# Expert gates transposed and multiplied by the second bias: from fp32 to three stacked bf16 parts

## The chip, the cores and the metric

One core of one Trainium2 chip runs the kernel. The metric is the device time of one execution in microseconds, as the median of several runs.

## What is computed

A layer of two parts works on `x` of 8 batches x 512 tokens x 128 features. The first part is a gated delta-rule attention in chunks of 128 tokens, with a layer norm ahead of it. The second part, which the change touches, is a layer norm and a mixture of 8 experts over all tokens:

```python
probs = softmax(x @ Wr + br)                    # 8 experts
gate = probs * keep                             # the experts up to a summed probability of 0.8
h = relu(einsum('bth,ehf->betf', x, W1) + b1)   # F = 512
y = einsum('betf,efh->beth', h, W2) + b2
out = x + einsum('bte,beth->bth', gate, y)
```

The share of the second bias in this is `gate @ b2`: for each token, 8 gates times an 8 x 128 matrix.

## The kernel before

The 8 batches stand in two halves (`h` = 0, 1) of four batches, and the 512 tokens of a batch in four chunks (`n` = 0 to 3) of 128. A group (n, h) is 4 tiles of 128 tokens x 128 features. There are 8 groups, and the kernel has 8 stages, called slots, one for each group's experts. In a slot, three groups are worked on at once: the experts of one group, the back half of the attention of the next (`back_at`), and the front half of the attention of the one after that (`front_at`). The last slot has experts only.

A slot has 32 units `u` (8 experts x 4 blocks of the hidden layer). The order within each engine is written out by hand, unit by unit, and every engine works through its own list in order, with semaphores between engines. In unit `u`:

- TensorE makes the up product of the unit (`up`, L1433: 3 matmuls of 512 columns), a quarter of an expert's down product, five units behind (`down`, L1420: 12 matmuls of 128 columns), and then the pieces of attention and router that tables set at this unit.
- ScalarE evicts the up product twice through Relu, as fp32 (`hf`, L614) and as fp16 (L618).
- VectorE first adds a tile of an expert's output, weighted by its gate, to the result (`gather`, L1058, nine units behind), then does its attention pieces, then takes the low fp16 half of the hidden layer (L1077, called "the low half of unit u" below), and then the router pieces that the tables set at this unit.
- GpSimd adds a carried term (L409), copies keys (L401) and makes log decays (L393) for the next group, and then solves a triangular system in 62 short steps (L435, L437), all from SBUF to SBUF.

The router is a list of numbered pieces (`prep_at`), and tables say in which unit each stands:

```python
BIASES = {12: (22,), 14: (24,), 16: (26,)}
ROUTER_AT = {0: (11, 12), 1: (13,), 2: (14,), ..., 7: (18, 19), 8: (20, 21), **BIASES}
ROUTER_FIRST = {..., 5: (18, 19), 6: (20, 21), **BIASES}
```

Piece 20 makes the gates on VectorE (L1034), piece 21 a scaled copy (L1037). Piece 22 transposes the gates on TensorE (L1405: 4 fp32 transposes of 128 x 8) and ScalarE evicts them (L602). Piece 24 multiplies them by `b2` (L1410: 4 fp32 matmuls with 8 rows of weights, 128 columns; each is two passes, so that the trace has 8). Piece 26 adds the product to the result on VectorE (L1042).

Around the units in question, a slot with attention has these pieces on its path: in unit 10 TensorE makes the product `T` (L1300), VectorE masks it to `Tn` (L864, after the gather of the unit and ahead of the low half), in unit 11 TensorE uses `Tn` (L1320), and VectorE adds the result to `X` (L871). In unit 13 TensorE starts the down product of the third expert, which waits until the four gathers of the first expert, the last of them that of unit 12, have emptied its bank.

Ahead of the slots stands a prologue: VectorE takes the statistics of all tokens (`statistics`, `moments`) and makes the attention products of group (0, 0) (L842), a mask (`Tn`, L1152) and `XT` (L1155); TensorE waits for them with its first transposes (L1287). The small weights, `b2` among them, come by DMA, issued by ScalarE (L461).

Of the kernel before, what the change touches and what calls it, by code (L numbers as in the profile page):

```python
# [23 lines left out]
P = 128  # L24
TILES = 4
# [11 lines left out]
RSQRT_SEED = float(0x5F3759DF)  # L37
PIECES = 4

ALU = mybir.AluOpType  # L40
# [4 lines left out]
BF16 = mybir.dt.bfloat16  # L45
# [4 lines left out]
def preln_layer(nc, x_in, W_write, W_read, W_alpha, W_beta, A_log, dt_bias, Wr, br, W1, b1, W2, b2, out):  # L50
    B, T, D = x_in.shape
# [12 lines left out]
    with ctx:  # L64
# [23 lines left out]
        br_bc = sb("br_bc", [P, E])  # L88
        b2_sb = sb("b2_sb", [E, D])
        b1r = sb("b1r", [E * FB, P])  # L90
# [71 lines left out]
        gates = [sb(f"gates{h}", [P, TILES, E]) for h in range(H)]  # L162
        gT = [sb("gT", [E, TILES, P])] * H

# [3 lines left out]
        def gq(bk):  # L168
# [38 lines left out]
        m = {k: sem("moe_" + k) for k in  # L207
             ("link", "xn", "xnT_ps", "xhi", "xlo", "lg_ps", "lg", "e", "gate", "gT_ps", "gT", "b2_ps", "acc0",
              "up_ps", "hf", "hhi", "hlo", "dn_ps", "acc", "stored")}
# [50 lines left out]

        BIASES = {12: (22,), 14: (24,), 16: (26,)}
        ROUTER_AT = {0: (11, 12), 1: (13,), 2: (14,), 3: (15,), 5: (16,), 6: (17,), 7: (18, 19), 8: (20, 21), **BIASES}
# [192 lines left out]
        def _(act):  # L455

            small = [(wwf[:, :], W_write), (wof[:, :], W_read), (b2_sb[:, :], b2),
                     (b1r[:, :], b1.rearrange("e (c p) -> (e c) p", p=P))]
# [133 lines left out]
            def prep_at(u, n, h):  # L592

                if u == 5:
                    act.wait_ge(m["xnT_ps"], done(n, h))
                    act.activation(xp[h][:, 0, :, :], tl(PREP), ACT.Copy, scale=X_SCALE).then_inc(m["xhi"], 1)  # L596
                if u == 10:
                    act.wait_ge(m["lg"], done(n, h))
                    act.activation(pe_[:, :, :], lg[:, :, :], ACT.Exp).then_inc(m["e"], 1)
                if u == 22:  # L600
                    act.wait_ge(m["gT_ps"], done(n, h))
                    act.activation(gT[h][:, :, :], bank[PREP][0:E, :].rearrange("p (t c) -> p t c", t=TILES),  # L602
                                   ACT.Copy).then_inc(m["gT"], 1)
# [98 lines left out]
        def _(dve):  # L702
# [123 lines left out]
            def weight_small():  # L826
# [8 lines left out]
                                         ALU.subtract).then_inc(small_scaled, 1)  # L835

            def att_products(n, h, bk):
                a = att[h]
# [95 lines left out]
            def prep_at(u, n, h):  # L934
# [100 lines left out]
                if u == 21:  # L1035
                    dve.wait_ge(m["gate"], done(n, h))
                    mlink(dve.tensor_scalar(gates[h][:, :, :], gate[h][:, :, :], wmax[:, 1:2], None, ALU.mult))  # L1037
                if u == 26:
                    prior()
# [55 lines left out]
            for h in range(H):  # L1095
                dve.nop().then_inc(att[h]["x1"], 1)
            dve.memset(wmax[:, :], 0.0).then_inc(scale_ready, 1)
            statistics(0)
            moments(0)
# [14 lines left out]
            statistics(3)  # L1114
            moments(1)

            dve.wait_ge(zero_done, 1 + H + H)
# [67 lines left out]
        def _(pe):  # L1185
# [201 lines left out]
            def prep_at(u, n, h):  # L1387
# [13 lines left out]
                if u == 22:  # L1401

                    pe.wait_ge(m["gate"], done(n, h))
                    for i in range(TILES):
                        ins = pe.transpose(bank[PREP][0:E, i * P:(i + 1) * P], gate[h][:, i, :], ident[:, :])  # L1405
                    ins.then_inc(m["gT_ps"], 1)
                if u == 24:
                    pe.wait_ge(m["gT"], done(n, h))
                    for i in range(TILES):
                        ins = pe.matmul(tl(PREP)[:, i, :], gT[h][:, i, :], b2_sb[:, :], start=True, stop=True)  # L1410
                    ins.then_inc(m["b2_ps"], 1)
# [150 lines left out]
```

## Time and profile before

| what | us |
|---|---|
| median of 3 runs (lowest to highest) | 564.6 (564.43 to 564.69) |
| the profiled execution, its own time | 566.99 |
| its span in the trace | 565.3 |
| TensorE busy with matmuls | 513.6 |
| VectorE busy | 419.6 |
| ScalarE busy | 424.2 |
| GpSimd busy | 205.9 |

The page of the profile adds up what each engine does over the whole span. The chain of waits goes back from the last instruction to what released it, and so shows what set the time in each stretch. The timeline lists an engine's instructions in order of time; behind an instruction, in brackets, stands how long the engine was idle before it and what released it. An instruction's time starts while the one before it still drains, so that the step from one start to the next can be shorter than the duration.

### The profile page before, as it was taken

Reading aid. Unit: us, or ns where it says so; the run is one execution under the profiler, and the core shown is the slowest. Engines: PE = TensorE matmul, PEld = TensorE weight load, DVE = VectorE, ACT = ScalarE, POOL = GpSimd, SP = SyncE. Lnnn points to the kernel's source line nnn. Section 1 sums busy time; section 2 is a strip of 40 time slices with the busy share of each in tenths; the row PEclk is TensorE's granted clock in tenths of the full one; section 3 lists DMA queues with packets and bytes.
Section 4 is the critical chain, followed back from the end, with each engine's and each line's share of the span. In section 5 each row is a group of like instructions: output and inputs, shape, how many; then the busy total and the mean of one; then the engine's idle time right before and its main releaser. Section 6 shows DMA issues by size and latency. Waiting matters only on the chain.

```text
span 565.3 us, 13673 instructions
## 1 busy us (share of the span) xinstructions
PE 513.6 (91%) x5115; PEld 400.5 (71%) x5115; DVE 419.6 (74%) x1191; ACT 424.2 (75%) x787; POOL 205.9 (36%) x496
## 2 busy tenths in 40 slices
PE   6967978997999899998999799989999899989996
PEld 5857965785688567875788578866787578756775
DVE  5766577788786968777776878686877786778675
ACT  1575549877786689677976798668967797679894
POOL 6028320287048800882068503880088100000000
PEclk8798797999999999999999999999999999999999
DMA  7810000100020001000020002000100000000000
GB/s 220 240 47 1 11 0 1 43 2 1 10 63 1 2 12 43 20 3 10 6 57 1 10 3 63 1 3 10 43 20 2 11 1 20 2 1 2 20 1 20
DMA packets 25201, 14.53 MB, mean 26 GB/s; under 512 B 9608, under 2 KB 23216, under 8 KB 25136
## 3 DMA queue, kind: packets, MB, share of 16 engines
q1 hardware_dynamic: 24784, 13.52, 9.2%
q8 instruction: 40, 0.66, 0.5%
q14 instruction: 25, 0.20, 0.1%
q10 hardware_dynamic: 352, 0.15, 0.1%
HBM read 10.65 MB, written 3.02 MB: 24 GB/s over the span
## 4 chain that ended last, share of the span: by engine, by line
PE 72%; DVE 15%; ACT 7%; issue 4%; DMA 1%; DVEq 0%; ACTq 0%
PE bank L1433 23%; PE bank L1420 22%; DVE hp L1077 6%; PE bank L1300 3%; ACT hp L618 3%; ACT w1f L614 2%; PE bank L1320 2%; PE bank L1338 2%; PE bank L1410 2%; PE bank L1241 1%; PE bank L1214 1%; PE bank L1341 1%; PE bank L1259 1%; PE bank L1322 1%; PE bank L1330 1%
## 5 line engine op out<-in xcount | busy, mean ns | idle before, releaser
L1077 DVE TENSOR_TENSOR hp<-w1f,hp 128x512 f16<-128x512 f32 x256 | 179.0, 699 | 90.1 <-ACT hp L618 89.4
L1420 PEld LDWEIGHTS bank<-w2p,hp 128*128 128x128 f16 x3072 | 192.4, 98 | 71.3 <-issue 10.7
L614 ACT ACTIVATE w1f<-bank,b1s 128x512 f32<-128x512 f32 x256 | 177.6, 694 | 66.1 <-PE bank L1433 59.9
L1420 PE MATMUL bank<-w2p,hp 128*128 128x128 f16 x3072 | 213.5, 219 | 8.1 <-DVE x_all L1058 8.1
L1433 PE MATMUL bank<-xp,w1p 128*128 128x512 f16 x768 | 209.6, 382 | 5.2 <-ACT hp L618 5.1
L618 ACT ACTIVATE hp<-bank,b1s 128x512 f16<-128x512 f32 x256 | 177.0, 691 | 0.0
L1433 PEld LDWEIGHTS bank<-xp,w1p 128*128 128x128 f16 x768 | 67.8, 98 | 43.4 <-ACT hp L618 6.5
L437 POOL TENSOR_TENSOR Yb<-Yb,Yt 128x120 f32<-128x120 f32 (+14 forms) x210 | 85.0, 405 | 16.5
L1058 DVE SCALAR_TENSOR_TENSOR x_all<-bank,gates,x_all 128x128 f32<-128x128 f32 x256 | 87.5, 344 | 3.5 <-PE bank L1420 1.8
L435 POOL TENSOR_TENSOR Yt<-Zb,Yb 128x120 f32<-128x120 f32 (+14 forms) x210 | 83.1, 396 | 16.5
L409 POOL TENSOR_TENSOR x_all<-Qs,x_all 128x512 f32<-128x512 f32 x6 | 7.7, 1282 | 158.2 <-ACT Qs L516 158.2
L1300 PE MATMUL bank<-X,LT 128*128 128x128 f32 x160 | 23.2, 289 | 2.3 <-DVE X L871 1.6
L864 DVE TENSOR_TENSOR Tn<-bank,join 128x512 f32<-128x512 f32 x20 | 13.8, 688 | 12.0 <-PE bank L1300 11.9
L1300 PEld LDWEIGHTS bank<-X,LT 128*128 128x128 f32 x160 | 20.1, 198 | 3.3 <-DVE X L871 2.4
L435 POOL TENSOR_TENSOR Yt<-Zb,unit 128x128 f32<-128x128 f32 x7 | 3.0, 422 | 45.6 <-DMA Zb<-lt_blocks 45.6
L596 ACT ACTIVATE xp<-bank 128x512 f16<-128x512 f32 x8 | 4.8, 597 | 19.1 <-PE bank L1392 19.1
L1392 PE MATMUL bank<-ident,rk 128*128 128x128 f32 x32 | 5.2, 285 | 13.7 <-DVE rk L978 13.7
L546 ACT ACTIVATE XT<-bank 128x512 f32<-128x512 f32 x12 | 7.1, 596 | 12.6 <-PE bank L1306 12.6
L486 ACT ACTIVATE x_all<-x_all,sc_nmr,sc_one 128x128 f32<-128x128 f32 x32 | 16.3, 517 | 0.0
L1214 PE MATMUL bank<-ident 128*128 128x128 f32 x96 | 14.6, 321 | 1.6 <-POOL ident L349 1.6
L1214 PEld LDWEIGHTS bank<-ident 128*128 128x128 f32 x96 | 14.1, 236 | 1.6 <-POOL ident L349 1.6
L871 DVE TENSOR_TENSOR X<-bank,X 128x512 f32<-128x512 f32 x12 | 8.3, 692 | 8.0 <-PE bank L1320 8.0
(210 smaller groups left out, 574.5 us busy)
## 6 DMA issues: line engine op xcount, KB each, us to landing
Zb<-lt_blocks SPq DMA_DIRECT2D x7, 512.0 KB, 4.4
x_all<-in_L_attn_out_dram SPq DMA_DIRECT2D x4, 512.0 KB, 5.6
w1f<-in_L_ffn_W_dram SPq DMA_DIRECT2D x1, 2048.0 KB, 10.7
w2f<-in_L_ffn_W_dram SPq DMA_DIRECT2D x8, 256.0 KB, 6.9
out_dram<-x_all SPq DMA_DIRECT2D x8, 256.0 KB, 2.3
lt_blocks<-LT SPq DMA_DIRECT2D x28, 16.0 KB, 1.5
x_blocks<-Yb SPq DMA_DIRECT2D x7, 64.0 KB, 1.5
XTD<-x_blocks SPq DMA_DIRECT2D x28, 16.0 KB, 1.7
```

Of the source, the lines that this page charges most:

```text
L435: slink(pool.tensor_tensor(Yt[:, :, lo:W], Zb[:, j, lo:W].unsqueeze(1).to_broadcast([P, COLS, W - lo]), y[:, :, j:j + 1].to_broadcast([P, ...
L437: slink(pool.tensor_tensor(Yb[:, :, lo:W], y[:, :, lo:W], Yt[:, :, lo:W], ALU.subtract))
L486: act.activation(xg(n, h)[:, i, :], xg(n, h)[:, i, :], ACT.Identity, scale=col(sc["one"], n, h, i), bias=col(sc["nmr"], n, h, i)).then_inc ...
L614: act.activation(hf[u % 2], bank[UP[u % 2]][:, :], ACT.Relu, bias=b1s[:, e, c:c + 1], scale=H_SCALE).then_inc(m["hf"], 1)
L618: act.activation(hp[e % 2][:, 0, c, :], bank[UP[u % 2]][:, :], ACT.Relu, bias=b1s[:, e, c:c + 1], scale=H_SCALE).then_inc(m["hhi"], 1)
L864: dve.tensor_tensor(Tn[h][:, :, :], tl(bk[0]), join[:, k, :].unsqueeze(1).to_broadcast([P, TILES, P]), ALU.mult).then_inc(a["Tn"], 1)
L1058: ins = dve.scalar_tensor_tensor(xg(n, h)[:, i, :], tl(DOWN[e % 2])[:, i, :], gates[h][:, i, e:e + 1], xg(n, h)[:, i, :], ALU.mult, ALU.add)
L1077: dve.tensor_tensor(hp[e % 2][:, 1, c, :], hf[u % 2], hp[e % 2][:, 0, c, :], ALU.subtract).then_inc(m["hlo"], 1)
L1214: pe.matmul(bank[b][:, 3 * P:4 * P], ident[:, :], ident[:, :], start=True, stop=True)
L1300: ins = pe.matmul(tl(bk[0])[:, i, :], LT[h][:, i, :], X[h][:, i, :], start=True, stop=True)
L1420: ins = pe.matmul(tl(DOWN[e % 2])[:, i, :], hp[e % 2][:, a, c, i * P:(i + 1) * P], w2p[:, w, e, c, :], start=(c == 0 and j == 0), stop=(c ...
L1433: ins = pe.matmul(bank[UP[u % 2]][:, :], w1p[:, w, e, c * P:(c + 1) * P], xp[h][:, a, :, :].rearrange("p t c -> p (t c)"), start=(j == 0), ...
```

## The change

The gates of a tile are taken apart into three bf16 parts (the rounded value, the rounded rest, and the rest of that). They are written into a tile `gx` of 96 columns: each of the three parts stands in the three blocks of 32 columns, 8 columns for a part, and 8 columns of each block stay zero. `b2` is loaded twelve times over into 96 rows and taken apart once, in the prologue, so that the rows of block k hold its part k. The product of the transposed `gx` with this stack sums all nine products of parts. Two router pieces, 27 and 28, in units 9 and 10 make `gx` with four VectorE instructions. The transposes become plain bf16 matmuls by a bf16 identity, with 96 columns of weights, and the bias product becomes 4 bf16 matmuls with 96 rows of weights.

```diff
-        b2_sb = sb("b2_sb", [E, D])
+        b2x = sb("b2x", [STACK, D])
+        b2r = sb("b2r", [STACK, D])
+        b2p = sb("b2p", [STACK, D], BF16)
...
-        gT = [sb("gT", [E, TILES, P])] * H
+        gx = sb("gx", [P, TILES, STACK], BF16)
+        gr = sb("gr", [P, TILES, E])
+        gT = [sb("gT", [STACK, TILES, P], BF16)] * H
...
-        BIASES = {12: (22,), 14: (24,), 16: (26,)}
+        BIASES = {9: (27,), 10: (28,), 12: (22,), 14: (24,), 16: (26,)}
...
-            small = [(wwf[:, :], W_write), (wof[:, :], W_read), (b2_sb[:, :], b2),
+            small = [(wwf[:, :], W_write), (wof[:, :], W_read), (b2x[:, :], b2.unsqueeze(0).to_broadcast([STACK // E, E, D])),
...
-                    act.activation(gT[h][:, :, :], bank[PREP][0:E, :].rearrange("p (t c) -> p t c", t=TILES),
+                    act.activation(gT[h][:, :, :], bank[PREP][0:STACK, :].rearrange("p (t c) -> p t c", t=TILES),
...
+            def bias_rows():
+                dve.wait_ge(small_landed, 16 * NSMALL)
+                link(dve.tensor_copy(b2p[:, :], b2x[:, :]))
+                link(dve.tensor_tensor(b2r[:, :], b2x[:, :], b2p[:, :], ALU.subtract))
+                link(dve.tensor_copy(b2p[32:64, :], b2r[32:64, :]))
+                link(dve.tensor_copy(b2p[64:96, :], b2r[64:96, :]))
+                dve.tensor_tensor(b2p[64:96, :], b2r[64:96, :], b2p[64:96, :], ALU.subtract).then_inc(m["b2_split"], 1)
+            gparts = gx[:, :, :].rearrange("p t (k a e) -> p t k a e", k=PARTS, e=E)
+            over = lambda t: t.unsqueeze(2).to_broadcast([P, TILES, PARTS, E])
...
+                if u == 27:
+                    dve.wait_ge(m["gate"], done(n, h))
+                    mlink(dve.tensor_copy(gparts[:, :, :, 0, :], over(gate[h][:, :, :])))
+                    prior()
+                    mlink(dve.tensor_tensor(gr[:, :, :], gate[h][:, :, :], gparts[:, :, 0, 0, :], ALU.subtract))
+                if u == 28:
+                    prior()
+                    mlink(dve.tensor_copy(gparts[:, :, :, 1, :], over(gr[:, :, :])))
+                    prior()
+                    dve.tensor_tensor(gparts[:, :, :, 2, :], over(gr[:, :, :]), gparts[:, :, :, 1, :], ALU.subtract).then_inc(m["gx"], 1)
...
+            link(dve.memset(gx[:, :, :], 0.0))
             statistics(0)
...
             moments(1)
+            bias_rows()
...
-                    pe.wait_ge(m["gate"], done(n, h))
+                    pe.wait_ge(m["gx"], done(n, h))
                     for i in range(TILES):
-                        ins = pe.transpose(bank[PREP][0:E, i * P:(i + 1) * P], gate[h][:, i, :], ident[:, :])
+                        ins = pe.matmul(bank[PREP][0:STACK, i * P:(i + 1) * P], gx[:, i, :], ident_b[:, :], start=True, stop=True)
...
                     pe.wait_ge(m["gT"], done(n, h))
+                    pe.wait_ge(m["b2_split"], 1)
                     for i in range(TILES):
-                        ins = pe.matmul(tl(PREP)[:, i, :], gT[h][:, i, :], b2_sb[:, :], start=True, stop=True)
+                        ins = pe.matmul(tl(PREP)[:, i, :], gT[h][:, i, :], b2p[:, :], start=True, stop=True)
```

## Rows read from the trace of the kernel before

**Rows 1.** The page's chain that ended last: shares of the span by engine.

```profile
PE 72%; DVE 15%; ACT 7%; issue 4%; DMA 1%; DVEq 0%; ACTq 0%
```

**Rows 2.** Chain of waits in the second slot: start us, us, what.

```profile
149.08 0.82 PE bank L1433 x3
...
168.86 1.10 PE bank L1320 x8
...
171.28 0.44 PE bank L1405 x4
...
172.37 0.67 PE bank L1420 x12
...
176.68 1.08 PE bank L1410 x8
177.77 0.75 PE bank L1433 x3
...
186.05 0.66 PE bank L1433 x3
```

**Rows 3.** Chain of waits in slots 1, 6, 7 and 8.

```profile
109.04 1.08 PE bank L1410 x8
...
414.62 0.95 PE bank L1320 x8
...
473.17 0.95 PE bank L1320 x8
...
533.00 1.08 PE bank L1410 x8
```

**Rows 4.** Timeline of VectorE in the second slot, units 8 to 12.

```profile
165.25 0.60 DVE L1034 TENSOR_TENSOR gate<-pr,k 128x32 f32<-128x32 f32 x1
165.88 0.95 DVE L1037 TENSOR_SCALAR gates<-gate,wmax 128x32 f32<-128x32 f32 x1
...
167.21 0.68 DVE L1077 TENSOR_TENSOR hp<-w1f,hp 128x512 f16<-128x512 f32 x1
167.81 0.35 DVE L1058 SCALAR_TENSOR_TENSOR x_all<-bank,gates,x_all 128x128 f32<-128x128 f32 x1
168.07 0.68 DVE L864 TENSOR_TENSOR Tn<-bank,join 128x512 f32<-128x512 f32 x1
168.67 0.68 DVE L1077 TENSOR_TENSOR hp<-w1f,hp 128x512 f16<-128x512 f32 x1
...
170.00 0.69 DVE L871 TENSOR_TENSOR X<-bank,X 128x512 f32<-128x512 f32 x1 [0.39 <-PE bank L1320]
...
171.21 0.35 DVE L1058 SCALAR_TENSOR_TENSOR x_all<-bank,gates,x_all 128x128 f32<-128x128 f32 x1
```

**Rows 5.** Timeline of GpSimd in the same stretch.

```profile
164.67 1.13 POOL L401 COPY wkx<-rkT_all 128x516 f32<-128x516 f32 x1
165.77 1.03 POOL L393 TENSOR_TENSOR ldU<-upto,sc_ld 128x512 f32<-128x512 f32 x1
...
167.24 0.97 POOL L437 TENSOR_TENSOR Yb<-unit,Yt 128x128 f32<-128x128 f32 x1
168.28 0.39 POOL L435 TENSOR_TENSOR Yt<-Zb,Yb 128x120 f32<-128x120 f32 x1
```

**Rows 6.** Tile gate: duration ns min/median/max, first and last start us.

```profile
L1034 DVE TENSOR_TENSOR gate<-pr,k x8: 182/499/604, 94.8 to 525.6; 128x32 f32<-128x32 f32 x8
```

**Rows 7.** Timeline of VectorE in slots 6 and 7, unit 10.

```profile
413.34 0.69 DVE L864 TENSOR_TENSOR Tn<-bank,join 128x512 f32<-128x512 f32 x1
...
471.89 0.69 DVE L864 TENSOR_TENSOR Tn<-bank,join 128x512 f32<-128x512 f32 x1 [0.35 <-PE bank L1300]
```

**Rows 8.** Timeline of VectorE in the prologue.

```profile
26.67 1.12 DVE L842 SCALAR_TENSOR_TENSOR LT<-bank,sc_beta,dec 128x128 f32<-128x128 f32 x4 [0.54 <-ACT dec L527]
...
29.09 0.69 DVE L1155 TENSOR_TENSOR XT<-Tn,ident 128x512 f32<-128x512 f32 x1
```

**Rows 9.** Timeline of TensorE in the prologue.

```profile
11.97 2.14 PE L1192 MATMUL bank<-ident,rk 128*128 128x128 f32 x8 [3.30 <-DVE rk L750]
...
30.57 0.60 PE L1287 MATMUL bank<-ident,XT 128*128 128x128 f32 x4
```

More of the change, by code:

```diff
@@ L38 @@
 PIECES = 4
+PARTS = 3
+STACK = 32 * PARTS
 ALU = mybir.AluOpType
@@ L207, in preln_layer @@
         m = {k: sem("moe_" + k) for k in
-             ("link", "xn", "xnT_ps", "xhi", "xlo", "lg_ps", "lg", "e", "gate", "gT_ps", "gT", "b2_ps", "acc0",
+             ("link", "xn", "xnT_ps", "xhi", "xlo", "lg_ps", "lg", "e", "gate", "gx", "b2_split", "gT_ps", "gT", "b2_ps", "acc0",
               "up_ps", "hf", "hhi", "hlo", "dn_ps", "acc", "stored")}
```

## The prediction

> **What bounds the kernel now.** I read the chain that ended last first. TensorE holds 72% of it [rows 1], so an edit on TensorE can count in full, but only in stretches where the chain stays on TensorE. The chain in order of time shows which these are. In the second slot it stays on TensorE without a break from 149.08 to 186.71, when the up product at 186.05 ends [rows 2]; units 9 to 14 lie inside. Both pieces that the change makes cheaper stand in this stretch as steps of the chain: the four transposes take 0.44 us and the bias product 1.08 us [rows 2]. The same 1.08 us stands in the chain of all eight slots, the first at 109.04 and the last at 533.00 [rows 3]. So what TensorE saves here is worth its full time, unless something else makes TensorE wait in the same slot.
>
> The second thing to see is such a wait. The step of L1320 in unit 11 takes 1.10 us in slot 2 [rows 2], but 0.95 us in slots 6 and 7 [rows 3]. VectorE's timeline says why: `Tn` (L864) starts at 168.07 and takes 0.68 us, so it ends at 168.75 [rows 4], and TensorE starts L1320 at 168.86 [rows 2]. TensorE already waits about 0.15 us there for VectorE. The new VectorE piece 27 stands right ahead of that, between the low half of unit 9, which starts at 167.21, and the gather at 167.81 [rows 4].
>
> **What TensorE saves.** The transposes go from 4 fp32 steps in 0.44 us to 4 bf16 matmuls of 128 columns. The down product has 12 fp16 matmuls of this size in 0.67 us, 0.056 us each [rows 2], so four cost 0.22 us. No row has 16-bit weights of 96 columns; the bounds are 0.22 us and, if nothing is saved, 0.44 us. It is nearest to the 128-column row, and I take 0.25: saved 0.19 us.
>
> A rule speaks against this. The Trainium skill, "TensorE: Matmul & The Clock Gate", section "Weight-path perf modes", says that the fast weight load is used only for 16-bit or narrower weights of exactly 128 columns, and the same page prices an ordinary load at columns / 1.2 ns, an estimate of 80 ns for 96 columns. Four transposes would then take 0.32 us, and the sum below would be some 0.6 us smaller over eight slots.
>
> The bias product's eight passes take 1.08 us where eight fp32 passes of the same 128 columns take 0.95 us (L1320 in slot 6) [rows 2, 3], and the up product behind it takes 0.75 us instead of 0.66 [rows 2]. So the 8-row weights cost 0.13 us in front and 0.09 us behind. The new product has four passes at 0.056, that is 0.22 us. Whether 96 rows keep the edges no row shows: 0 or 0.22 us. Ninety-six rows are nearer to the full 128, which show no edge, than to 8, and I take 0: saved 1.08 + 0.09 - 0.22 = 0.95 us.
>
> Together 0.19 + 0.95 = 1.14 us a slot, 9.1 us in eight. Bounds: with no saving on the transposes and with edges kept, 0.73 us a slot, 5.8 us; with neither loss, 1.17 us, 9.4 us.
>
> **What VectorE adds in the slots.** Piece 27 is a copy of 96 elements and a difference of 32, piece 28 a copy and a difference of 96 each. A 32-element operation costs 0.18 us undisturbed (the least of L1034) [rows 6], one of 128 elements 0.35 us [rows 4]; I take 0.25 for 96. Undisturbed, each piece costs 0.4 to 0.5 us.
>
> In slot 2 they are not undisturbed. The gate operation took 0.60 us instead of 0.18 and ended at 165.85 [rows 4, 6], just when GpSimd's L401 ended (164.67 + 1.13 = 165.80) [rows 5]. The next, L1037, took 0.95 us and ended at 166.83, with L393 (165.77 + 1.03 = 166.80). In return L437, issued at 167.24 just behind the low half of unit 9, took 0.97 us [rows 5]. So small VectorE operations within SBUF and GpSimd's operations here run one after the other. Piece 27 meets just this: at 167.81 GpSimd has L437 under way, until 168.21. The copy then ends at about 168.28, GpSimd's next operation of 0.39 us [rows 5] goes first, and the difference ends near 168.72. Its drain overlaps the gather by some 0.08, so the gather starts near 168.64 instead of 167.81: piece 27 costs 0.85 us. Bounds: 0.4 with no turn lost, and 1.55 if the two operations wait as long as the two gate operations did (0.60 + 0.95).
>
> `Tn` ends 0.85 us later, and TensorE has no slack there, so it loses 0.85 us. Behind `Tn` on VectorE stand the low half of unit 10, piece 28 and `X`. Piece 28 meets the same solve and costs the same 0.85 us; before `X`, VectorE was idle 0.39 us [rows 4]. VectorE is free of its gather near 169.61, now 1.7 us later, at 171.31, so `X` starts 1.31 us late. The gather of unit 12 (171.21 for 0.35) [rows 4] then ends at about 172.87. TensorE's down product in unit 13 waits for that gather; it started at 172.37 [rows 2], and now comes at 172.37 + 0.85 - 0.19 = 173.03. It just fits, and I charge 0.1 us for the close call. TensorE's transposes, with `gx` ready near 171.3, come at 171.28 + 0.85 and do not wait. Together 0.95 us a slot in slots 2 to 5, which repeat this pattern: 3.8 us.
>
> In slot 6 the solve runs too, but `Tn` ends at 414.03 [rows 7] and TensorE takes it at 414.62 [rows 3], so 0.59 us is free: `Tn` costs 0.25 us, at most 0.95 with what comes behind; I take 0.6. In slot 7 GpSimd's solves are over. Piece 27 costs 0.4 us, of which VectorE's idle 0.35 us ahead of `Tn` takes most [rows 7], and `Tn` then has a slack of 473.17 - 472.58 = 0.59 us [rows 3, 7]: nothing. Slot 8 has no attention behind the two pieces and no solve: nothing. In slot 1 there is no solve yet, and the two pieces stand ahead of the front half's products rather than of `Tn`: 0.1 us. Sum of the waits: 3.8 + 0.6 + 0.1 = 4.5 us.
>
> **What costs nothing.** The splitting of `b2` in the prologue is five operations, about 1.2 us by the durations above, ahead of L842. VectorE was idle 0.54 us there [rows 8], so `XT` ends near 29.78 + 0.66 = 30.44, and TensorE uses it at 30.57 [rows 8, 9]: covered, by 0.1 us. Without this cover it would cost 0.66 us, once. The wider load of `b2` and the clearing of `gx` lie in the start. TensorE sits idle 3.30 us there for VectorE's `rk` [rows 9], so a load that lands up to that much later moves nothing. ScalarE's eviction has the same 512 elements a partition as before. The new waits of TensorE, for `gx` and for the split bias, hold the whole list of TensorE behind them, but are long fulfilled when it arrives.
>
> **Sum.** 9.1 - 4.5 = 4.6 us off the profiled execution's own 566.99 (span 565.3), 562.4. That execution stands 2.4 us above the median 564.6; off the median the forecast is 560.0 us, 0.8% faster. A change of 0.2%, 1.1 us, is about what can be told from none here.
>
> **Rivals.**
>
> *VectorE's pieces cost only their own time.* The low half of unit 10 began at 168.67 [rows 4], just as GpSimd's L435 ended (168.28 + 0.39) [rows 5], and lost nothing, so a turn can fall well. Against it speak L1034 and L1037. Slots 2 to 5 then lose 0.4 us each, the rest nothing: 9.1 - 1.6 = 7.5 us, 557.1 us. Chance 0.2.
>
> *VectorE becomes the bound (slower).* If each piece costs 1.55 us in the five slots with a solve, `Tn` is 1.55 us late. `X` starts at 169.61 + 3.1 = 172.71, 2.7 us late, and the gather of unit 12 ends at 174.27, while TensorE comes at 172.37 + 1.55 - 0.19 = 173.73. It loses 2.1 us in each of slots 2 to 5 and 0.35 less, 1.75, in slot 6: 8.4 + 1.75 + 0.1 - 9.1 = 1.15 us slower, 565.8 us. It decides from 1.87 us a slot on, where the waits eat the 9.1 us. For it: L1037 did wait 0.95 us [rows 4]. Against: the operations that it met were 1.0 us long, those of the solve 0.4 us [rows 5]. Chance 0.12.
>
> *One pass is not that cheap (no change).* If a bf16 matmul with 96-wide weights or rows costs what an fp32 transpose costs, 0.11 us, and the edges stay, a slot saves 1.08 + 0.09 - 0.44 - 0.22 = 0.51 us, 4.1 us in all, against 4.5 us of waits: 565.0 us. Only the missing row speaks for it. Chance 0.13.
>
> **How the numbers follow.** The forecast has a chance of 0.55, with its own range of 558 to 562.5 (waits of piece 27 between 0.6 and 1.1 us, savings between 1.0 and 1.17 us a slot). Faster by over 0.2%: the forecast, the first rival, less a small part for a poor outcome of the forecast, 0.73. Within 0.2%: the third rival and that small part, 0.15. Slower: the second, 0.12. The range to hold 8 in 10 reaches from 556.8 (highest saving 9.4, least waits 1.6) to 564.0 (least saving 5.8 with waits of 5.2).
>
> **What would show it.** L1405 should fall to about 0.25 us for four and L1410 to 0.22, with the up product behind it at 0.65. L1320 in slots 2 to 5 should start about 0.8 us after TensorE is ready, with VectorE's `Tn` as what ends the wait, and its step in the chain be near 1.9 us; in slots 6 and 7 it should wait little. The four new operations should take 0.35 to 0.6 us while the solve runs and 0.18 to 0.25 us in slots 7 and 8. The prediction is wrong if L1320 does not wait longer, if the down product of unit 13 waits for its gather by more than 0.3 us, or if the transposes stay above 0.35 us.

## The result, and the profile after

The changed kernel takes 560.76 us (median of 20 runs, 557.58 to 566.84), the kernel before beside it 564.65 us: a ratio of 0.9924, 95% interval 0.9907 to 0.9940. It is 0.7% faster by the medians and 0.8% by the ratio; forecast were 560.0 us and 0.8%. The ratio leaves out one slow run of the changed kernel, that of 566.84 us. The profiled execution of the changed kernel took 560.64 us, its span is 558.9 us.

In the page's chain that ended last, shares of the span by engine, TensorE has fallen from 72% [rows 1]; VectorE and ScalarE have gained.

```profile
PE 63%; DVE 20%; ACT 10%; issue 5%; DMA 1%; DVEq 0%; ACTq 0%
```

The lines of the code have moved: the up product is L1464, the down product L1451, the transposes L1435, the bias product L1441, the step that uses `Tn` L1350, `Tn` itself L882, the gather L1086. The chain of waits of the changed kernel in slot 2 (start us, us, what), which answers to [rows 2]:

```profile
165.95 0.39 DVE gx L1058
...
167.04 0.61 DVE Tn L882
...
167.69 1.16 PE bank L1350 x8
...
170.17 0.22 PE bank L1435 x4
...
171.04 0.79 PE bank L1451 x12
...
175.48 0.22 PE bank L1441 x4
175.70 0.65 PE bank L1464 x3
```

Three things are to be seen. The transposes fell from 0.44 to 0.22 us, the bias product from 1.08 to 0.22, and the up product behind it takes 0.65 instead of 0.75. In return the chain, which did not leave TensorE here before, goes through VectorE's new `gx` and on to `Tn`. And the down product of unit 13 takes 0.79 instead of 0.67 us: it waits 0.12 us for its gather.

What TensorE itself shows of the wait, in its timeline of the changed kernel (in brackets the idle time ahead and its releaser):

```profile
167.69 1.16 PE L1350 MATMUL bank<-Tn,XTD 128*128 128x128 f32 x8 [0.77 <-DVE Tn L882]
```

The timeline of VectorE in the changed kernel, units 8 to 12 of slot 2, answers to [rows 4]:

```profile
163.31 0.60 DVE L1052 TENSOR_TENSOR gate<-pr,k 128x32 f32<-128x32 f32 x1
163.94 0.95 DVE L1055 TENSOR_SCALAR gates<-gate,wmax 128x32 f32<-128x32 f32 x1
...
165.27 0.68 DVE L1105 TENSOR_TENSOR hp<-w1f,hp 128x512 f16<-128x512 f32 x1
165.87 0.46 DVE L1058 CAST gx<-gate 128x96 bf16<-128x96 f32 x1
166.36 0.42 DVE L1060 TENSOR_TENSOR gr<-gate,gx 128x32 f32<-128x32 f32 x1
166.70 0.34 DVE L1086 SCALAR_TENSOR_TENSOR x_all<-bank,gates,x_all 128x128 f32<-128x128 f32 x1
166.97 0.68 DVE L882 TENSOR_TENSOR Tn<-bank,join 128x512 f32<-128x512 f32 x1
...
168.19 0.44 DVE L1063 CAST gx<-gr 128x96 bf16<-128x96 f32 x1
168.67 0.47 DVE L1065 TENSOR_TENSOR gx<-gr,gx 128x96 bf16<-128x96 f32 x1
```

GpSimd's in the same stretch, as in [rows 5]:

```profile
165.30 0.96 POOL L443 TENSOR_TENSOR Yb<-unit,Yt 128x128 f32<-128x128 f32 x1
166.34 0.39 POOL L441 TENSOR_TENSOR Yt<-Zb,Yb 128x120 f32<-128x120 f32 x1
```

The engines take turns as foretold: the copy ends at 165.87 + 0.46 = 166.33, just behind GpSimd's L443 (165.30 + 0.96 = 166.26); then comes GpSimd's L441, which ends at 166.73, and the difference ends at 166.78. From the start of the low half of unit 9 to the gather of unit 10 it is now 166.70 - 165.27 = 1.43 us, before 167.81 - 167.21 = 0.60 [rows 4]: piece 27 costs 0.83 us.

The chain of the changed kernel in slots 6 and 7 answers to [rows 3]. L1350 waits in slot 6 (for 0.08 us; its step behind a wait is 1.16 instead of 0.95) and not in slot 7, and the two cheap pieces stand in slot 7 too:

```profile
411.48 1.16 PE bank L1350 x8
...
469.17 0.95 PE bank L1350 x8
...
471.44 0.22 PE bank L1435 x4
...
476.62 0.22 PE bank L1441 x4
```

The tiles `gx` and `gT` over the whole changed kernel (duration ns least, median, greatest; first and last start us). The least of each VectorE operation is that of slots 1, 7 and 8, where no solve runs beside it, the median that of the slots with one:

```profile
L1435 PEld LDWEIGHTS bank<-ident_b,gx x32: 123/123/123, 102.3 to 524.7; 128*96 128x96 bf16 x32
...
L1058 DVE CAST gx<-gate x8: 203/456/464, 97.6 to 521.9; 128x96 bf16<-128x96 f32 x8
L1060 DVE TENSOR_TENSOR gr<-gate,gx x8: 191/412/420, 97.8 to 522.1; 128x32 f32<-128x32 f32 x8
L1063 DVE CAST gx<-gr x8: 201/432/443, 101.1 to 523.5; 128x96 bf16<-128x96 f32 x8
L1065 DVE TENSOR_TENSOR gx<-gr,gx x8: 257/465/470, 101.4 to 523.7; 128x96 bf16<-128x96 f32 x8
```

**Where the time went, slot by slot.** A slot is counted here from the start of the statistics of one layer norm of the experts (`mst`, L953 before, L971 after) to the next, the last to the end of the span; what lies ahead of the first mark is "start" (prologue and slot 1). In us, from the profiled executions of all kernels of this study:

| kernel | start | 2 | 3 | 4 | 5 | 6 | 7 | 8 | span |
|---|---|---|---|---|---|---|---|---|---|
| before | 129.49 | 59.23 | 61.71 | 61.35 | 61.35 | 61.24 | 58.50 | 72.43 | 565.3 |
| after | 125.90 | 60.65 | 61.12 | 61.12 | 61.11 | 60.48 | 57.31 | 71.21 | 558.9 |
| e1_pieces_alone | 129.43 | 60.16 | 62.23 | 62.23 | 62.22 | 61.50 | 58.48 | 72.35 | 568.6 |
| e2_matmuls_alone | 125.97 | 59.90 | 60.42 | 60.42 | 61.94 | 61.87 | 57.32 | 71.36 | 559.2 |
| e3_pieces_later | 126.53 | 59.90 | 60.48 | 62.15 | 60.50 | 62.03 | 57.30 | 72.01 | 560.9 |
| e4_no_solve | 128.20 | 59.54 | 60.47 | 60.46 | 60.45 | 59.95 | 57.30 | 71.23 | 557.6 |
| e5_eight_rows | 125.64 | 60.89 | 61.41 | 61.40 | 61.40 | 60.59 | 57.53 | 71.44 | 560.3 |
| e6_bias_later | 124.62 | 59.10 | 61.15 | 61.14 | 61.14 | 60.49 | 57.31 | 71.25 | 556.2 |
| e7_both_later | 125.99 | 60.02 | 60.48 | 62.14 | 60.49 | 61.88 | 57.32 | 72.08 | 560.4 |
| e8_after_again | 132.14 | 60.67 | 61.12 | 61.12 | 61.12 | 60.48 | 57.31 | 71.24 | 565.2 |
| e9_after_filled | 128.84 | 59.05 | 61.11 | 61.13 | 61.12 | 60.48 | 57.31 | 71.26 | 560.3 |
| e10_later_filled | 128.00 | 58.21 | 60.47 | 60.49 | 60.48 | 60.22 | 57.32 | 72.01 | 557.2 |
| e11_before_filled | 129.73 | 59.24 | 61.71 | 61.34 | 61.34 | 61.24 | 58.51 | 72.39 | 565.5 |
| e12_matmuls_filled | 124.92 | 58.26 | 60.41 | 60.41 | 60.42 | 60.18 | 57.32 | 71.38 | 553.3 |

After against before, slots 4 and 5 gain 0.23 and 0.24 us, slot 6 0.76, slots 7 and 8 1.19 and 1.22 (slot 3 gains 0.59, of which 0.36 is a delay in the kernel before: its slot 3 is that much longer than its slots 4 and 5). Slot 2 got 1.42 us longer, and the start 3.59 us shorter. The first is not the change's work, and in the second what slot 1 saves can't be told from what the prologue does by itself. The windows of the changed kernel, slots 2 and 3 (busy us and instructions of TensorE, its weight loads, VectorE, ScalarE and GpSimd; then the granted clock, 1.00 being the level of 2.4 GHz; the share and GB/s of the DMAs):

```profile
125.90:186.55 60.65, 54.28 (x554) 41.40 (x552) 46.81 (x127) 44.21 (x84) 32.23 (x76) 0.97 0.07 18
186.55:247.67 61.12, 57.07 (x604) 43.89 (x603) 48.39 (x132) 48.72 (x91) 29.32 (x66) 1.00 0.07 17
```

In slot 2 the granted clock was 0.97 on the mean, while slots 2 to 7 of the kernel before all had 1.00. The experiments come to what that does.

### The profile page after: what moved, and what is told of

The parts are those of the page before. It is cut to its first block, busy times and chain, and to the rows that moved or that the text cites. A ratio compares the mean times of both kernels' runs of the same rounds, so it can differ in the third digit from the quotient of the medians.

```text
span 558.9 us, 13657 instructions
## 1 busy us (share of the span) xinstructions
PE 502.7 (90%) x5083; PEld 390.0 (70%) x5083; DVE 430.3 (77%) x1229; ACT 423.6 (76%) x787; POOL 205.3 (37%) x496
## 4 chain that ended last, share of the span: by engine, by line
PE 63%; DVE 20%; ACT 10%; issue 5%; DMA 1%; DVEq 0%; ACTq 0%
PE bank L1464 20%; PE bank L1451 19%; DVE hp L1105 7%; ACT hp L624 3%; ACT w1f L620 3%; PE bank L1330 2%; DVE x_all L1086 2%; PE bank L1350 2%; PE bank L1368 2%; PE bank L1271 2%; PE bank L1289 1%; PE bank L1360 1%; PE bank L1371 1%; PE bank L1244 1%; PE bank L1352 1%
## 5 line engine op out<-in xcount | busy, mean ns | idle before, releaser
L1451 PEld LDWEIGHTS bank<-w2p,hp 128*128 128x128 f16 x3072 | 192.2, 98 | 73.1 <-issue 11.9
L1451 PE MATMUL bank<-w2p,hp 128*128 128x128 f16 x3072 | 213.7, 220 | 8.5 <-DVE x_all L1086 8.5
L1464 PE MATMUL bank<-xp,w1p 128*128 128x512 f16 x768 | 210.2, 383 | 5.2 <-ACT hp L624 5.1
L1464 PEld LDWEIGHTS bank<-xp,w1p 128*128 128x128 f16 x768 | 67.9, 98 | 42.4 <-ACT hp L624 6.5
L443 POOL TENSOR_TENSOR Yb<-Yb,Yt 128x120 f32<-128x120 f32 (+14 forms) x210 | 89.4, 426 | 16.5
L1086 DVE SCALAR_TENSOR_TENSOR x_all<-bank,gates,x_all 128x128 f32<-128x128 f32 x256 | 87.6, 344 | 3.5 <-PE bank L1451 1.8
L441 POOL TENSOR_TENSOR Yt<-Zb,Yb 128x120 f32<-128x120 f32 (+14 forms) x210 | 77.8, 370 | 16.4
L882 DVE TENSOR_TENSOR Tn<-bank,join 128x512 f32<-128x512 f32 x20 | 13.7, 686 | 9.3 <-PE bank L1330 9.2
L441 POOL TENSOR_TENSOR Yt<-Zb,unit 128x128 f32<-128x128 f32 x7 | 3.3, 475 | 46.3 <-DMA Zb<-lt_blocks 46.3
L1422 PE MATMUL bank<-ident,rk 128*128 128x128 f32 x32 | 5.7, 303 | 13.9 <-DVE rk L996 13.9
L1244 PE MATMUL bank<-ident 128*128 128x128 f32 x96 | 13.1, 299 | 1.6 <-POOL ident L355 1.6
L1422 PEld LDWEIGHTS bank<-ident,rk 128*128 128x128 f32 x32 | 3.7, 150 | 15.1 <-DVE rk L996 15.1
L1244 PEld LDWEIGHTS bank<-ident 128*128 128x128 f32 x96 | 12.5, 213 | 1.6 <-POOL ident L355 1.6
```

Source lines behind the costliest of these rows:

```text
L441: slink(pool.tensor_tensor(Yt[:, :, lo:W], Zb[:, j, lo:W].unsqueeze(1).to_broadcast([P, COLS, W - lo]), y[:, :, j:j + 1].to_broadcast([P, ...
L443: slink(pool.tensor_tensor(Yb[:, :, lo:W], y[:, :, lo:W], Yt[:, :, lo:W], ALU.subtract))
L882: dve.tensor_tensor(Tn[h][:, :, :], tl(bk[0]), join[:, k, :].unsqueeze(1).to_broadcast([P, TILES, P]), ALU.mult).then_inc(a["Tn"], 1)
L1086: ins = dve.scalar_tensor_tensor(xg(n, h)[:, i, :], tl(DOWN[e % 2])[:, i, :], gates[h][:, i, e:e + 1], xg(n, h)[:, i, :], ALU.mult, ALU.add)
L1244: pe.matmul(bank[b][:, 3 * P:4 * P], ident[:, :], ident[:, :], start=True, stop=True)
L1451: ins = pe.matmul(tl(DOWN[e % 2])[:, i, :], hp[e % 2][:, a, c, i * P:(i + 1) * P], w2p[:, w, e, c, :], start=(c == 0 and j == 0), stop=(c ...
```

## The experiments

The theory is the prediction's: TensorE saves 1.14 us a slot, and piece 27, stretched by turns with GpSimd's solve, holds `Tn` up and gives 0.95 us back in slots 2 to 5. The rivals are that the pieces cost only their own 0.4 us, that something else than the solve stretches them, or that the savings themselves are smaller than thought. Line numbers in the diffs' kernels differ by a few.

### e1_pieces_alone: only VectorE's new work

The kernel before, with pieces 27 and 28 in units 9 and 10, whose result nobody reads.

```diff
-        BIASES = {12: (22,), 14: (24,), 16: (26,)}
+        BIASES = {9: (27,), 10: (28,), 12: (22,), 14: (24,), 16: (26,)}
...
+                if u == 27:
+                    dve.wait_ge(m["gate"], done(n, h))
+                    mlink(dve.tensor_copy(gparts[:, :, :, 0, :], over(gate[h][:, :, :])))
+                    prior()
+                    mlink(dve.tensor_tensor(gr[:, :, :], gate[h][:, :, :], gparts[:, :, 0, 0, :], ALU.subtract))
+                if u == 28:
...
```

> The kernel before with router pieces 27 and 28 added on VectorE in units 9 and 10; TensorE, ScalarE and the prologue stay as before, and the stacked tile is written but not used. Theory (the waits behind piece 27 pay back half of the saving): TensorE waits for Tn in unit 11 about 0.85 us longer in slots 2 to 5 and up to 0.6 us in slot 6, nothing in the others, so 4.5 us slower than before, 569.1 us (0.8%). Rival (the pieces cost only their own 0.4 us in slots 2 to 5): 1.6 us slower, 566.2 us. Rival (the pieces are hidden): no change.

Measured: 570.33 us, before 564.49; ratio 1.0084, interval 1.0063 to 1.0106: slower. By the table the slots get longer by 0.93 (slot 2), 0.52, 0.88, 0.87, 0.26, -0.02 and -0.08 us, 3.4 in all. The pieces thus cost 0.9 us in slots 2, 4 and 5 (slot 3 is held against the one that was 0.36 us longer before), 0.26 us in slot 6, where the solve runs too, and nothing in slots 7 and 8. The sum is less than the 4.5 us foretold, but the rival by which they cost their own 0.4 us, 1.6 us in all, falls. The medians differ by 5.8 us, but the profiled execution of before is itself 2.4 us above its median; between the two spans it is 568.6 - 565.3 = 3.3 us. The single runs say the same: all six of this kernel have a mean granted clock of 0.971 or 0.972, and the runs of before with that clock, 566.6 to 567.2 us, lie 3.3 us below them.

### e2_matmuls_alone: only TensorE's saving

The changed kernel without the four VectorE operations; it leaves the share of the second bias out.

```diff
-                if u == 27:
...
-                if u == 28:
...
-                    pe.wait_ge(m["gx"], done(n, h))
+                    pe.wait_ge(m["gate"], done(n, h))
```

> The changed kernel without the four VectorE operations of pieces 27 and 28: the stacked tile stays zero, so the share of the second bias is left out of the output; the transposes wait for the gates as before. Theory: the full saving on TensorE shows, 1.14 us in each of eight slots, 9.1 us in all: 555.5 us (1.6% faster). Rival (the saving itself is small and the waits cost little): about the changed kernel's 560.8 us.

Measured: 561.46 us, before 564.49; ratio 0.9935, interval 0.9908 to 0.9961. That was a miss: no more of a gain than that of the whole change. The table shows where it went. Slot 4 is 0.93 us shorter than before, but slots 5 and 6 take 61.94 and 61.87 us and are longer than before, with a mean granted clock of 0.97; slot 2 has that clock too. The next experiment shows the same loss more closely, and e12 is this kernel without it.

### e3_pieces_later: both pieces out of the way of `Tn`

```diff
-        BIASES = {9: (27,), 10: (28,), 12: (22,), 14: (24,), 16: (26,)}
+        BIASES = {10: (27,), 12: (28,), 13: (22,), 15: (24,), 16: (26,)}
```

> The changed kernel with piece 27 in unit 10 and piece 28 in unit 12 (each behind Tn or behind the gather that the down product of unit 13 waits for), the transposes in unit 13 and the bias product in unit 15. All operations stay. Theory: the wait for Tn in unit 11 falls back to the 0.15 us of before in slots 2 to 5 and nothing is late in its place, so nearly all of the 9.1 us shows: 556 us, 1.5% faster than before. Rival (VectorE's added 1.7 us in a slot costs wherever it stands): the time of the changed kernel, 560.8 us.

Measured: 562.64 us, before 564.49; ratio 0.9948, interval 0.9926 to 0.9970: a miss as well. But slots 3 and 5 take 60.48 and 60.50 us, 0.6 less than in the changed kernel: there the wait is gone, as the theory has it. Slots 4 and 6, with the same work, take 62.15 and 62.03. The windows of this kernel, slots 3 and 4, and then a stretch of slot 4 (columns as above):

```profile
186.40:246.90 60.50, 57.08 (x604) 43.88 (x603) 48.26 (x131) 48.74 (x91) 29.27 (x66) 1.00 0.07 18
246.90:309.06 62.16, 58.73 (x604) 44.73 (x603) 48.29 (x131) 48.75 (x91) 29.27 (x66) 0.97 0.07 18
...
256.00:258.00 2.00, 2.00 (x15) 1.53 (x14) 0.00 (x0) 1.32 (x3) 0.43 (x3) 0.50 0.11 33
```

The two slots have the same 604 matmuls; slot 4 lost 1.66 us. From 256 to 258 us the granted clock was 0.50, the level of 1.2 GHz. The timeline of TensorE in this kernel shows what came ahead, in slots 3 and 4:

```profile
194.37 0.66 PE L1422 MATMUL bank<-ident,rk 128*128 128x128 f32 x4 [1.90 <-DVE rk L996]
...
254.85 0.68 PE L1422 MATMUL bank<-ident,rk 128*128 128x128 f32 x4 [1.90 <-DVE rk L996]
255.34 1.47 PE L1464 MATMUL bank<-xp,w1p 128*128 128x512 f16 x3
```

In both slots TensorE sat idle for 1.90 us, waiting for VectorE's `rk` (here the tokens behind the layer norm, which TensorE transposes for the router); in one the clock fell behind it (the up product takes 1.47 us instead of 0.81), in the other not. So the loss isn't in the pieces, and the wait alone doesn't decide it. Slot 2 of this kernel has the loss too. In the changed kernel it is slot 2 alone (its wait for `rk` is 2.80 us), in e2 slots 2, 5 and 6; the profile of the kernel before, whose waits for `rk` are nearly as long (2.62 us in slot 2, 1.86 in slot 4), has it in none of slots 2 to 7.

### e4_no_solve: GpSimd's solve left out

```diff
+            pool.memset(Yb[:, :, :], 0.0).then_inc(solve_link, 1)
...
-                steps = 2 * (W - 1)
+                steps = 0
...
-                for j in range(W - 1):
-                    lo = j + 1 if j else 0
-                    y = Yb if j else unit
-                    slink(pool.tensor_tensor(Yt[:, :, lo:W], ...
-                    slink(pool.tensor_tensor(Yb[:, :, lo:W], ...
```

> The changed kernel with GpSimd's 62 steps of the triangular solve left out (its result is zero, so the output lacks this part of the attention); all waits and transfers stay. Theory (the new operations are long because GpSimd's operations take turns with them): in slots 2 to 6 the four operations take 0.19 to 0.27 us each instead of 0.41 to 0.47, piece 27 moves the gather by 0.35 us instead of 0.83, and TensorE's idle time ahead of the Tn product in unit 11 falls from 0.77 us to about 0.3 us. Rival (they are long by their shape or their place in the slot): 0.41 to 0.47 us as before.

Measured, in one run: 559.33 us, before 564.67. Slots 3 to 5 take 60.46 us, 0.66 less than with the solve. Tile `gx` of this kernel:

```profile
L1054 DVE CAST gx<-gate x8: 203/204/205, 100.3 to 520.6; 128x96 bf16<-128x96 f32 x8
L1056 DVE TENSOR_TENSOR gr<-gate,gx x8: 191/193/193, 100.5 to 520.8; 128x32 f32<-128x32 f32 x8
```

With the solve the same two took 0.46 and 0.41 us in the median; without it 0.20 and 0.19 in every slot. Piece 27 now puts the gather off by 0.34 us instead of 0.83, and TensorE's wait for `Tn` falls from 0.77 to 0.30 us, both as expected. The timeline of TensorE in this kernel, slot 4 (L1346 is the product that uses `Tn`):

```profile
289.93 1.16 PE L1346 MATMUL bank<-Tn,XTD 128*128 128x128 f32 x8 [0.30 <-DVE Tn L878]
```

It is the turns with GpSimd that double the operations, and the rival of another cause falls. The Trainium skill, "SBUF — State Buffer", section "SBUF: two separate sides", says that a VectorE operation with two inputs in SBUF, or in one of its two-port modes, and a GpSimd operation hold a shared pair of ports in turn, each for its whole length. The trace agrees for the difference, which has two inputs (0.19 against 0.41 us); the copy has one (0.20 against 0.46 us), and in which mode it ran no run shows.

### e5_eight_rows: the bf16 bias product with 8 rows of weights

```diff
-                        ins = pe.matmul(tl(PREP)[:, i, :], gT[h][:, i, :], b2p[:, :], start=True, stop=True)
+                        ins = pe.matmul(tl(PREP)[:, i, :], gT[h][0:E, i, :], b2p[0:E, :], start=True, stop=True)
```

> The changed kernel with only the first 8 of the 96 rows in the bias product, in bf16 (the finer parts of gates and bias are left out). Theory (the extra time around the product of before came from its 8 rows): 0.13 us in front and 0.09 us behind come back, so the product stands with about 0.35 us in the chain instead of 0.22, and the up product behind it with 0.75 instead of 0.65; 0.2 us a slot. Rival (the extra time came from the two fp32 passes): 0.22 and 0.65 us stay.

Measured, in one run: 562.05 us, before 564.67. The chain of waits of this kernel in slot 4:

```profile
236.59 0.32 PE bank L1441 x4
236.91 0.75 PE bank L1464 x3
```

With 96 rows these are 0.22 and 0.65 us. So 8 rows cost 0.10 us in front and 0.10 behind, in bf16 as in fp32 (0.13 and 0.09 by the prediction), and slots 3 to 5 become 0.28 us longer: 0.20 us here, and 0.07 us more where the slots meet, where TensorE waits 0.71 us instead of 0.64 for VectorE's gather. The edges of the old product were its 8 rows, and the stack of 96 does away with them.

### e6_bias_later: the split of `b2` moved behind the first products

```diff
-            bias_rows()
...
+                if (k, part) == (2, 1):
+                    bias_rows()
```

> The changed kernel with only the five operations on the second bias moved, in the prologue, behind the second doubling step. Theory (in the prologue they cost what XT is late, 0.19 us, once): 0.2 us faster than the changed kernel, which can't be told from none. Rival (they also shift the prologue against the steps of TensorE's granted clock, which differs between runs of the changed kernel): the times gather where the kernel before has its, or spread otherwise, by up to 3 us.

Measured: 557.93 us (6 runs, 557.30 to 562.59), before 564.67; ratio 0.9895, interval 0.9862 to 0.9928. Slots 3 to 8 are those of the changed kernel to 0.04 us; the 2.7 us between the spans lie in the start (1.28) and in slot 2 (1.55, where the clock stayed at 1.00 this time). VectorE's own part in it can be read. In the changed kernel `XT` started at 30.40 us and ended at 31.09, and TensorE's transposes in the prologue, a step of 0.45 us in the chain of the kernel before, took 0.64; the split stood in the way by 0.19 us. The timeline of VectorE in the changed kernel, and its chain of waits:

```profile
30.40 0.69 DVE L1185 TENSOR_TENSOR XT<-Tn,ident 128x512 f32<-128x512 f32 x1
```

```profile
31.24 0.64 PE bank L1317 x4
```

That is 0.2 us of the 2.7. The rest goes with the clock, which isn't shown to come of the move: four of the six runs lie at 557.3 to 557.9 us, and 6 of the changed kernel's 20 at 557.6 to 558.1.

### e7_both_later: e3 and e6 together

> As the kernel with the pieces later, and in the prologue the five operations on the second bias stand behind the second doubling step instead of ahead of the first attention products. Theory: the first transposes of the prologue no longer wait 0.19 us for XT, so 0.2 to 0.7 us faster than with the pieces alone later, 555.5 us. Rival (the prologue's time is set elsewhere): no difference from it.

Measured: 562.12 us, before 564.49; ratio 0.9935, interval 0.9911 to 0.9958. Slots 2, 4 and 6 lost their 1.6 us to the clock again, as in e3. The 555.5 us expected were missed, and of the two kernels' difference, 0.5 us, nothing can be said.

### e8_after_again: the changed kernel once more

The same code as the changed kernel, to see how far it agrees with itself.

> The changed kernel again, beside the last one on the same chip: 560.8 us median, in groups near 557.8, 560.7 and 563.2 us; the groups should go with the mean granted clock, 0.978, 0.975 and 0.962, as in the first runs, while the slots from the second on have the same lengths.

Measured: 561.95 us (10 runs, 557.58 to 566.91), before 564.67; ratio 0.9937, interval 0.9915 to 0.9958. Slots 2 to 8 agree with the first profile to 0.03 us each, and the start is 6.24 us longer. The times gather with the clock as expected: 557.6 us at 0.981, 560.6 to 561.6 at 0.974 or 0.975, 562.3 to 562.7 at 0.962 or 0.963. The windows of this run up to 66 us, and of the first up to 60 us, both with the same 281 matmuls:

```profile
0.00:66.00 66.00, 51.34 (x281) 46.36 (x282) 41.91 (x178) 30.84 (x73) 30.00 (x106) 0.77 0.40 110
```

```profile
0.00:60.00 60.00, 44.26 (x281) 39.41 (x282) 41.06 (x176) 30.84 (x73) 27.04 (x93) 0.89 0.44 120
```

The prologue of one and the same program takes 6 us more or less, at a granted clock of 0.77 or 0.89. A profiled start can therefore not be held against another one, and differences are to be taken from slot 3 on.

### e9_after_filled to e12_matmuls_filled: the wait for `rk` filled

If the clock falls behind TensorE's wait for `rk`, matmuls whose result nobody reads, put into the wait, should keep it up. Six fp32 matmuls of 128 columns go ahead of piece 5 of the router, which waits for the layer norm:

```diff
                 if u == 5:
+                    if (n, h) != (0, 0):
+                        spin(6, ATT[0])
                     pe.wait_ge(m["xn"], done(n, h))
```

This edit was made in the changed kernel (e9), in e7 (e10), in the kernel before (e11) and in e2 (e12).

> The changed kernel with six unused matmuls (12 fp32 passes of 0.117 us, 1.4 us) in each of slots 1 to 7 ahead of TensorE's wait for rk, where it sits idle 1.9 us. Theory (in some slots TensorE drops to the lower granted clock behind this idle stretch, which costs 1.6 us a time): the granted clock stays at 1.00 there, no slot from the second on is 1.6 us longer than 61.1 (slots 3 to 5), 60.5, 57.3 and 71.2 us, the second takes 59.1, and the median falls by 1 to 2 us against the changed kernel, to 559 us. Rival (the drops come from elsewhere, or the unused matmuls delay the transposes): the drops stay, or the slots get longer.

> The kernel with pieces 27 and 28 and the bias operations later, and the six unused matmuls ahead of each wait for rk. Theory: slots 3 to 5 at 60.5, slot 6 at 60.4, slot 7 at 57.3 and slot 8 at 71.2 us without exception, 1.9 to 2.0 us less than the changed kernel in slots 3 to 6 together; the median 556 to 557.5 us, the fastest version. Rival (the clock drops move to another place): 562 us as without them.

> The kernel before with the six unused matmuls ahead of each wait for rk. Theory: the profile of before shows no drop of the clock from the second slot on, so nothing changes, 564.5 us within 0.3 us. Rival (the unused matmuls speed up or delay every slot): a change in slots 2 to 7 alike.

> The changed kernel without the four VectorE operations (the share of the second bias is left out of the output), with the six unused matmuls. Theory: slots 3 to 5 at 60.4, slots 6 to 8 at 60.2, 57.3 and 71.3 us without exception; from the second slot's end on 370 us, 6.5 us less than before; the median near 555.5 to 557 us. Rival (the full saving is not there): slots 3 to 5 stay near 61 us.

Measured, beside 564.63 us for the kernel before:

| kernel | us (runs) | ratio | interval |
|---|---|---|---|
| e9_after_filled | 561.63 (10) | 0.9927 | 0.9896 to 0.9958 |
| e10_later_filled | 558.74 (6) | 0.9881 | 0.9857 to 0.9904 |
| e11_before_filled | 565.69 (12) | 1.0008 | 0.9987 to 1.0030 |
| e12_matmuls_filled | 556.09 (6) | 0.9840 | 0.9814 to 0.9867 |

In none of the four profiled executions does a slot from 2 to 7 lose time to the clock; in the table, slots 3 to 5 are alike within each kernel (but for the delay in slot 3 of the kernel before). The other runs have no trace, and some of e9, at 564.5 and 565.4 us with a clock of 0.961 and 0.964, lost time somewhere. The kernel before, which lost nothing there, gains nothing by it, slot for slot: the filling has no worth of its own. (Its median is 1.1 us higher, within the interval; six of its 12 runs have the clock of 0.971 or 0.972.) For e9 the expectation missed: its slots are as expected, but its start still varies, and its median isn't lower than that of the changed kernel.

e12 now shows TensorE's saving alone. By the medians it is 564.63 - 556.09 = 8.5 us, against 9.1 in the prediction, but these hold the start with its clock. Slots 2 to 8 together are 7.4 us shorter than in e11 (7.0 without the delay in its slot 3), where 8.0 were foretold. Where slot 4 is 61.34 us in e11 it is 60.41 in e12, 0.93 less, and the timeline of TensorE says what became of the rest of the saving. First e11 (the down product is L1422 there, the transposes for `rk` L1394, the product `T` L1300):

```profile
251.95 0.83 PE L1422 MATMUL bank<-w2p,hp 128*128 128x128 f16 x12 [0.65 <-DVE x_all L1058]
...
258.58 0.66 PE L1394 MATMUL bank<-ident,rk 128*128 128x128 f32 x4 [0.46 <-DVE rk L978]
...
289.74 1.11 PE L1300 MATMUL bank<-X,LT 128*128 128x128 f32 x8
...
311.16 0.83 PE L1422 MATMUL bank<-w2p,hp 128*128 128x128 f16 x12
```

And e12 (L1443, L1414, L1320):

```profile
244.84 0.83 PE L1443 MATMUL bank<-w2p,hp 128*128 128x128 f16 x12 [0.79 <-DVE x_all L1076]
...
251.58 0.65 PE L1414 MATMUL bank<-ident,rk 128*128 128x128 f32 x4 [0.56 <-DVE rk L996]
...
282.74 1.11 PE L1320 MATMUL bank<-X,LT 128*128 128x128 f32 x8
...
302.98 0.83 PE L1443 MATMUL bank<-w2p,hp 128*128 128x128 f16 x12
```

From `T` to the last down product of the slot it is 311.16 - 289.74 = 21.42 us in e11 and 302.98 - 282.74 = 20.24 in e12: TensorE saves 1.18 us there. Of this, 0.14 and 0.10 us come back where the slots meet, as longer waits for VectorE's gather (0.79 instead of 0.65) and for `rk` (0.56 instead of 0.46). 1.18 - 0.24 is the 0.93 of the table, to rounding.

The same stretch with the pieces, in the timeline of TensorE of e9 (the changed kernel, filled; the down product is L1453):

```profile
288.07 1.11 PE L1330 MATMUL bank<-X,LT 128*128 128x128 f32 x8
...
291.28 1.16 PE L1350 MATMUL bank<-Tn,XTD 128*128 128x128 f32 x8 [0.78 <-DVE Tn L882]
...
309.27 0.83 PE L1453 MATMUL bank<-w2p,hp 128*128 128x128 f16 x12
```

It is 309.27 - 288.07 = 21.20 us long: the pieces put 0.96 us into it, and 0.22 us of the saving are left. The waits for the gather and for `rk` are 0.64 and 0.47 us in e9, as long as in e11; as long as the pieces hold TensorE up, nothing comes back where the slots meet.

e10 does all the work, has the shortest slots 3 to 6 of the kernels that do, and lies 5.9 us below the kernel before. Its 558.74 us miss the 556 to 557.5 expected, and whether it is the fastest isn't settled: the median of e6 is 557.93 us, though its runs spread up to 562.59. Beside the changed kernel e10 gains 0.64 us in each of slots 3 to 5 (60.47 to 60.49 instead of 61.12) and loses 0.8 in slot 8, which was expected at 71.2 us. There no attention stands between the pieces and the transposes, and the transposes, moved together with the pieces, wait 0.64 us for `gx`. The chain of waits of e10 in slot 8 (its transposes are L1438):

```profile
523.92 0.27 DVE gx L1065
...
524.24 0.42 PE bank L1438 x4
```

A table that keeps the old units for slot 8 alone wasn't tried.

## Why the prediction was right

- **TensorE saves 1.14 us a slot.** Confirmed: 1.18 in slot 4 (e12 against e11), 1.19 and 1.22 in slots 7 and 8 (after against before). The transposes, taken at 0.25 us, are at 0.22. The 96 columns do load more slowly, 123 ns each by the tile's row against 98 ns for the 128 columns of the down product, but four loads, 0.49 us on TensorE's load side, left the chain's step at 0.22. The estimate of 0.32 us for that step, which the prediction worked out from the Trainium skill, "TensorE: Matmul & The Clock Gate", section "Weight-path perf modes", and the load price on the same page, does not hold in the trace, and measurement decides. The product is at 0.22 us, and the edges went with the 8 rows (e5).
- **Piece 27 costs 0.85 us by turns with GpSimd.** Confirmed: 0.83, with the order of the operations as worked out; e4 shows the solve as the cause of 0.49 us of it; the other 0.34 are the piece's own. `Tn` is what TensorE waits for, 0.77 us; the step foretold near 1.9 us stands in the chain as this wait and 1.16 us behind it.
- **The down product of unit 13 just fits, 0.1 us.** It waits 0.12. TensorE starts 0.15 us behind the gather's end, as after its other waits for a gather in this trace; the sum left that hand-over out and charged the 0.1 for the close call.
- **Waits of 0.95 us in slots 2 to 5.** Confirmed: 0.96 us in slot 4 (e9 against e12), so that 1.14 - 0.95 = 0.19 us a slot was foretold and 0.23 and 0.24 measured. What the sum did not hold is that these 0.95 us could not all be won back: without the pieces the slot is only 0.71 us shorter (61.12 and 60.41), since TensorE then waits 0.24 us longer for VectorE's gather and layer norm where the slots meet. So TensorE's saving isn't worth its full time even without a new wait: 0.93 us of 1.18 in slot 4.
- **Slot 6 loses 0.6.** 0.76 is gained there instead of 1.14 - 0.6 = 0.54, and e1 shows a cost of 0.26 us: the lower of the two bounds, `Tn` alone, was the right one.
- **Slots 7 and 8 lose nothing.** Confirmed (1.19 and 1.22 us gained); undisturbed, the four operations take 0.19 to 0.26 us, where 0.18 to 0.25 were foretold.
- **The split of `b2` is covered by 0.1 us.** Not so: TensorE waited 0.19 us for it.
- **Sum.** Slots 2 to 8 without the clock's loss (slot 2 from e9) come to 431.4 us against 435.8 before, 4.4 less; foretold for these slots were 3.6, and 4.6 with slot 1, which can't be read for the start's own variation. The medians differ by 3.9 us. Right in its mechanism, then, and the largest error of a term within the slots is slot 6. That the median came within 0.8 us of the forecast is in part luck: it depends on the group of times, below, into which it falls.

What the prediction did not see at all is the clock. All but two of the changed kernel's 20 times gather at 557.6 to 558.1, 560.5 to 560.9 and 562.7 to 563.6 us, with mean granted clocks of 0.978 to 0.981, 0.974 or 0.975 and 0.962 to 0.969, and the median lies in the middle group. The kernel before has two groups, near 564.5 and 566.7 us, with its median in the lower; from the lower group of the one to the lower of the other it would be some 6.6 us. Why the clock falls in one slot and not in the next with the same wait, and why the prologue varies, stays open.

## What to carry to other kernels

When a small operation is added to VectorE while GpSimd works on SBUF, price it with the turn that it loses (0.4 us instead of 0.2 here), and look for the unit of work in which nothing waits for it. A saving on the engine that leads the chain is worth its length only up to the next place where another engine's work ends last: taking the new wait away too would have won 0.71 of its 0.95 us. And when a run contradicts the sum, lay the slots side by side with their granted clock before doubting the sum.

## What the runs showed of the hardware

- TensorE's granted clock fell to 0.50, the level of 1.2 GHz, shortly after a wait of 1.90 us, and the slot lost 1.66 us; a neighbouring slot with the same wait lost nothing (e3). With matmuls in the wait, which left 0.47 us of it in slot 4 of e9, no slot from 2 to 7 lost any in the profiled executions of e9 to e12.
- The same program's prologue took 60 or 66 us for the same 281 matmuls, at a granted clock of 0.89 or 0.77.
- Four bf16 matmuls with 8 rows of weights cost 0.10 us more in front and 0.10 us more in the product behind them than with 96 rows (e5).
- VectorE's operations of 32 and 96 elements took 0.41 to 0.47 us beside GpSimd's chain of operations of 0.4 us and longer, and 0.19 to 0.26 us without it (e4).
